# One operand of VectorE's products and one-hot matrices comes from a PSUM bank

**Profile.** The page is one execution under the profiler, slowest core; times in us unless marked ns, Lnnn a source line. Parts: engine busy times, 40 slices in busy tenths (PEclk is TensorE's granted clock), DMA queues, the critical chain, the costliest instruction groups (busy, mean ns, idle before and its releaser), DMA issues. The chain is left out here.

```text
span 3880.5 us, 63162 instructions
## 1 busy us (share of the span) xinstructions
PE 3385.4 (87%) x21285; PEld 2825.5 (73%) x21286; DVE 1781.5 (46%) x3941; ACT 794.6 (20%) x1877; POOL 1924.2 (50%) x1887
## 2 busy tenths in 40 slices
PE   4999999778888888799999999999998499639998
PEld 3888888545555555698989898988988366439998
DVE  5444444467666666544544454544543333201111
ACT  2222222100000000122222222222221133113332
POOL 0000000167777777577777777777776000143232
PEclk8999999889888898788989989889898699769999
DMA  3444444423333333233333333333333511001111
GB/s 134 199 198 196 198 199 199 187 76 96 97 96 97 97 96 98 70 106 99 103 101 101 104 101 104 99 100 103 100 103 87 181 57 57 20 20 54 54 52 39
DMA packets 140549, 415.42 MB, mean 107 GB/s; under 512 B 41794, under 2 KB 66874, under 8 KB 134098
## 3 DMA queue, kind: packets, MB, share of 16 engines
q0 software_dynamic: 88752, 243.07, 21.7%
q1 hardware_dynamic: 51746, 171.74, 11.2%
HBM read 260.04 MB, written 155.57 MB: 107 GB/s over the span
## 5 line engine op out<-in xcount | busy, mean ns | idle before, releaser
L493 POOL DMA_INDIRECT g_queries_rows<-table,k_idxT x980 | 1089.0, 1111 | 325.4 <-issue 288.3
L493 POOL DMA_INDIRECT g_keys_rows<-table,k_idxT x588 | 615.9, 1047 | 252.3 <-issue 171.2
L522 PE MATMUL g_queries_sum<-g_queries_hot,g_queries_rows 128*128 128x64 f32 x3920 | 507.7, 286 | 94.6 <-DMA g_queries_rows<-table,k_idxT 84.5
L522 PEld LDWEIGHTS g_queries_sum<-g_queries_hot,g_queries_rows 128*128 128x128 f32 x3920 | 488.3, 203 | 108.8 <-issue 102.0
L437 PE MATMUL r_acc<-r_w_high,r_xT 128*128 128x512 f32 x1960 | 538.2, 393 | 11.4 <-DVE r_xT L390 11.4
L816 ACT COPY q_fT<-q_turned 128x512 f32<-128x512 f32 x441 | 255.7, 587 | 978.4 <-PE q_turned L925 978.3
L937 PE MATMUL q_y<-k_mom,q_fT 128*128 128x66 f32 x3136 | 435.7, 285 | 0.0
L437 PEld LDWEIGHTS r_acc<-r_w_high,r_xT 128*128 128x128 f32 x1960 | 365.3, 188 | 85.8 <-issue 11.7
L937 PEld LDWEIGHTS q_y<-k_mom,q_fT 128*128 128x128 f32 x3136 | 410.4, 204 | 17.0 <-issue 17.0
L522 PEld LDWEIGHTS g_keys_sum<-g_keys_hot,g_keys_rows 128*128 128x128 f32 x2352 | 303.7, 209 | 152.9 <-issue 135.5
L522 PE MATMUL g_keys_sum<-g_keys_hot,g_keys_rows 128*128 128x64 f32 x2352 | 323.1, 296 | 101.5 <-DMA g_keys_rows<-table,k_idxT 76.6
(11 more groups left out here) (243 smaller groups left out, 3974.1 us busy)
## 6 DMA issues: line engine op xcount, KB each, us to landing
table<-k_aggT SPq DMA_DIRECT2D x49, 2560.0 KB, 7.5
g_queries_rows<-table,k_idxT POOLq DMA_INDIRECT x980
rows<-n_both SPq DMA_DIRECT2D x7, 1792.0 KB, 6.4
g_keys_rows<-table,k_idxT POOLq DMA_INDIRECT x588
k_wd<-in_L_ffn_Wd_dram POOLq DMA_DIRECT2D x8, 1024.0 KB, 19.5
x<-q_res SPq DMA_DIRECT2D x49, 128.0 KB, 2.0
n_both<-x SPq DMA_DIRECT2D x7, 896.0 KB, 5.1
r_x<-in_x_dram POOLq DMA_DIRECT2D x48, 128.0 KB, 2.3
```

Source lines behind the costliest of these rows:

```text
L493: self.nc.gpsimd.indirect_dma_start(self.rows[:, j, t, :], None, self.table, bass.IndirectOffsetOnAxis(ap=self.keep.idxT[:, col:col + 1], ...
L522: last = self.nc.tensor.matmul(self.sum[:, j % 2, k * WIN:(k + 1) * WIN], self.rows[:, j, t, k * P:(k + 1) * P], self.hot[:, j, t, :], sta ...
```

**Starting point.**

| what | value |
|---|---|
| median of 3 runs | 3880.79 us (3876.03 to 3885.76) |
| the profiled execution, its own time | 3882.18 us |
| its span | 3880.5 us |
| TensorE busy | 3385.4 us (87%) |
| VectorE busy | 1781.5 us (46%) |
| ScalarE busy | 794.6 us (20%) |
| GpSimd busy | 1924.2 us (50%) |
| DMA, mean over the span | 107 GB/s |

**Reference program.**

```python
xn = layernorm(x)                                   # 6250 x 256
# graph part: 200,000 edges, 20 relations
h_all = einsum('ni,rio->nro', xn, weight)           # 6250 x 20 x 256, the "table"
agg = segment_sum(h_all[edge_src, rel] * norm, edge_dst)   # here dst-sorted node = src of the input
# attention part, 8 heads of 32
q, k, v = split(xn @ Wqkv.T + bqkv)
qn, kn = normalize(q * s) * (s * temperature), normalize(k) * s
v1 = concat([1, v]) / N
y = 0.5 * einsum('bhni,bhnj,bhije->bhne', qn, qn, einsum('bhni,bhnj,bhne->bhije', kn, kn, v1))
y += s**2 * (qn @ (kn.T @ v1)) + s**4 * sum(v1)
y = y[..., 1:] / y[..., :1]
x1 = x + relu(agg) + y @ Wproj.T + bproj
# then layernorm, gate, and one of eight experts for each node
```

**Modification.** A PSUM bank, `Beside`, holds a second copy of the scaled keys or queries (with the wrapped shifts), the row of offsets and, copied each tile, the norms of the tile's edges. The products read one operand from the SBUF copy and the shifted one from the bank. The first one-hot operation reads the offsets, and the second the norms, from the bank. The eight banks are shared out anew: in the keys' loop the projection and the sums share two banks, with the new waits this needs, and in the queries' loop the transposed output and the projected output share one bank.

```diff
 class Gather:
-        self.sum = s.ps(f"{k}_sum", [P, 2, 512])
+        self.beside = None
+        if own_banks:
+            banks = s.ps(f"{k}_sum", [P, 2, 512])
+            self.sums = [banks[:, j % 2, 0:KC * WIN] for j in range(per)]
...
     def vector_hot(...):
+        offsets, norms = self.keep.offsets[:], cols(self.keep.nrmT)
+        if self.beside is not None:
+            offsets = self.beside.offsets
+            self.nc.vector.tensor_copy(self.beside.norms, self.keep.nrmT[:, self.cols(at)]).then_inc(self.norms_ready, 1)
+            norms = self.beside.norms.rearrange("p (c o) -> p c o", o=1).broadcast_to(shape)
         after(v, self.summed, self.per * (i - 1))
-        self.nc.vector.tensor_tensor(hot, self.keep.offsets[:].rearrange("p (o w) -> p o w", o=1).broadcast_to(shape),
+        self.nc.vector.tensor_tensor(hot, offsets.rearrange("p (o w) -> p o w", o=1).broadcast_to(shape),
                                      cols(self.keep.winT), ALU.is_equal).then_inc(self.equal_ready, 1)
         if between:
             between()
+        if self.beside is not None:
+            v.wait_ge(self.norms_ready, i + 1)
         v.wait_ge(self.equal_ready, i)
-        self.nc.vector.tensor_tensor(hot, hot, cols(self.keep.nrmT), ALU.mult).then_inc(self.hot_ready, 1)
+        self.nc.vector.tensor_tensor(hot, hot, norms, ALU.mult).then_inc(self.hot_ready, 1)
...
+class Beside:
+    def __init__(self, s, name, per):
+        self.bank = s.ps(name, [P, 512])
+        self.z = self.bank[:, 0:HEADS * DW].rearrange("p (h d) -> p h d", d=DW)
+        self.offsets = self.bank[:, HEADS * DW:HEADS * DW + WIN]
+        self.norms = self.bank[:, HEADS * DW + WIN:HEADS * DW + WIN + per * GE]
+
+    def vector_fill(self, nc, g, v, keep):
+        nc.vector.tensor_copy(self.offsets, keep.offsets[:]).then_inc(g.norms_ready, 1)
+        v.wait_ge(g.norms_ready, 1)
...
-def pair_features(nc, out, z, hp, ready):
-    a = z[:, 2 * hp:2 * hp + 2, :]
-    part = a.ap[0]
-    shifted = bass.AP(a.tensor, a.offset, [part, (DW, 2), (1, SHIFTS), (1, D)])
-    plain = bass.AP(a.tensor, a.offset, [part, (DW, 2), (0, SHIFTS), (1, D)])
+def pair_features(nc, out, z, zs, hp, ready):
+    a, b = z[:, 2 * hp:2 * hp + 2, :], zs[:, 2 * hp:2 * hp + 2, :]
+    shifted = bass.AP(b.tensor, b.offset, [b.ap[0], (DW, 2), (1, SHIFTS), (1, D)])
+    plain = bass.AP(a.tensor, a.offset, [a.ap[0], (D, 2), (0, SHIFTS), (1, D)])
...
-    nc.vector.tensor_tensor(out[:, :, 0:D], z[:, :, 0:D], z[:, :, SHIFTS:DW], ALU.mult).then_inc(ready, 1)
-    nc.vector.tensor_copy(out[:, :, D:RES], z[:, :, 0:D]).then_inc(ready, 1)
+    nc.vector.tensor_tensor(out[:, :, 0:D], z, zs[:, :, SHIFTS:DW], ALU.mult).then_inc(ready, 1)
+    nc.vector.tensor_copy(out[:, :, D:RES], z).then_inc(ready, 1)
...
 def moments(nc, keep, g):
-        proj = s.ps("m_proj", [P, 512])
+        turn = s.ps("m_turn", [P, 2, 512])
+        proj = turn[:, 0, :]
+        g.sums = [turn[:, (j + 1) % 2, 0:KC * WIN] for j in range(GPT_KEYS)]
         acc = s.ps("m_acc", [P, HP + 1, 512])
+        g.beside = beside = Beside(s, "m_beside", GPT_KEYS)
...
-                for a, n in ((0, D), (D, SHIFTS)):
-                    last = nc.vector.scalar_tensor_tensor(out=kd[:, :, a:a + n], in0=heads(kv[:, 0:C], D)[:, :, 0:n],
+                for out, n in ((kd[:], D), (beside.z[:, :, 0:D], D), (beside.z[:, :, D:DW], SHIFTS)):
+                    nc.vector.scalar_tensor_tensor(out=out, in0=heads(kv[:, 0:C], D)[:, :, 0:n],
...
             def project(t):
                 pe.wait_ge(x_ready, t)
                 after(pe, kv_ready, t - 1)
+                after(pe, g.added, GPT_KEYS * (t - 3) + 2)
...
                     if hp == 0 and not is_last(i):
                         project(i + 1)
+                    if hp == 1 and not is_last(i):
+                        pe.wait_ge(kv_ready, i + 1)
                     if hp < g.per:
                         g.tensor_sum(pe, i, hp)
...
 def readout(nc, keep, table, x, x1):
-        oTp = s.ps("q_oTp", [P, 512])
-        out = s.ps("q_out", [P, 512])
+        both = s.ps("q_out", [P, 512])
+        oTp, out = both[:, 0:C], both[:, C:2 * C]
+        g.beside = beside = Beside(s, "q_beside", GPT_QUERIES)
...
-                for a, n in ((0, D), (D, SHIFTS)):
-                    nc.vector.tensor_tensor(qd[:, :, a:a + n], heads(q[:], D)[:, :, 0:n],
+                for out, n in ((qd[:], D), (beside.z[:, :, 0:D], D), (beside.z[:, :, D:DW], SHIFTS)):
+                    nc.vector.tensor_tensor(out, heads(q[:], D)[:, :, 0:n],
                                             scaled.broadcast_to([P, HEADS, n]), ALU.mult).then_inc(qd_ready, 1)
...
             def turn_output(i):
                 pe.wait_ge(o_ready, i)
                 after(pe, oT_ready, i - 1)
+                after(pe, res_ready, i - 1)
```

More of the change, by code:

```diff
@@ L447, with __init__ @@
 class Gather:
-    def __init__(self, nc, s, keep, table, first, per, tag, counted=0):
+    def __init__(self, nc, s, keep, table, first, per, tag, counted=0, own_banks=True):
         self.nc, self.keep, self.table, self.first, self.per = nc, keep, table, first, per
         self.counted = counted
+        self.beside = None
         k = f"g_{tag}"
         self.rows = s.sb(f"{k}_rows", [P, per, GE, C])
-        self.where = s.sb(f"{k}_where", [P, per, GE], I32)
         self.hot = s.sb(f"{k}_hot", [P, per, GE, WIN])
         self.node_regs = [nc.vector.alloc_register(f"{k}_node{j}") for j in range(per)]
-        self.sum = s.ps(f"{k}_sum", [P, 2, 512])
-        self.where_ready, self.pool_go = s.sem("where_ready"), s.sem("pool_go")
+        if own_banks:
+            banks = s.ps(f"{k}_sum", [P, 2, 512])
+            self.sums = [banks[:, j % 2, 0:KC * WIN] for j in range(per)]
         self.equal_ready = s.sem("equal_ready")
+        if counted:
+            self.where = s.sb(f"{k}_where", [P, per, GE], I32)
+            self.where_ready, self.pool_go = s.sem("where_ready"), s.sem("pool_go")
+        else:
+            self.norms_ready = s.sem("norms_ready")
         self.gathered = s.sems("gathered", per)
@@ L521, in tensor_sum @@
             for k in range(KC):
-                last = self.nc.tensor.matmul(self.sum[:, j % 2, k * WIN:(k + 1) * WIN],
+                last = self.nc.tensor.matmul(self.sums[j][:, k * WIN:(k + 1) * WIN],
                                              self.rows[:, j, t, k * P:(k + 1) * P], self.hot[:, j, t, :],
@@ L531, in vector_add @@
         self.nc.vector.tensor_tensor(self.keep.aggT[:, :, bass.ds(node, WIN)], self.keep.aggT[:, :, bass.ds(node, WIN)],
-                                     self.sum[:, j % 2, 0:KC * WIN].rearrange("p (k w) -> p k w", w=WIN),
+                                     self.sums[j].rearrange("p (k w) -> p k w", w=WIN),
                                      ALU.add).then_inc(self.added, 1)
+class Beside:
[7 more added lines that the diff above has]
+        v.wait_ge(g.norms_ready, 1)
 def heads(a, n):
@@ L554, in pair_features, with rest_features @@
                             plain, shifted, ALU.mult).then_inc(ready, 1)
-def rest_features(nc, out, z, ready):
-    nc.vector.tensor_tensor(out[:, :, 0:D], z[:, :, 0:D], z[:, :, SHIFTS:DW], ALU.mult).then_inc(ready, 1)
-    nc.vector.tensor_copy(out[:, :, D:RES], z[:, :, 0:D]).then_inc(ready, 1)
+def rest_features(nc, out, z, zs, ready):
+    nc.vector.tensor_tensor(out[:, :, 0:D], z, zs[:, :, SHIFTS:DW], ALU.mult).then_inc(ready, 1)
+    nc.vector.tensor_copy(out[:, :, D:RES], z).then_inc(ready, 1)
 def root_inverse(nc, step, inv, sd, ss):
@@ L579, in moments @@
         ss, sd, inv = (s.sb(f"m_{n}", [P, HEADS]) for n in ("ss", "sd", "inv"))
-        kd = s.sb("m_kd", [P, HEADS, DW])
+        kd = s.sb("m_kd", [P, HEADS, D])
         kk = s.sb("m_kk", [P, PAIRS])
@@ L630, in norm @@
                 after(v, v_ready, HP * (t - 1))
-                nc.vector.tensor_tensor(kv[:], proj[:], keep.bias_qkv[:, C:3 * C], ALU.add).then_inc(kv_ready, 1)
+                nc.vector.tensor_tensor(kv[:], proj, keep.bias_qkv[:, C:3 * C], ALU.add).then_inc(kv_ready, 1)
                 v.wait_ge(squared, t)
@@ L637, in norm @@
                 scaled = inv[:].rearrange("p (h o) -> p h o", o=1)
-                for a, n in ((0, D), (D, SHIFTS)):
-                    last = nc.vector.scalar_tensor_tensor(out=kd[:, :, a:a + n], in0=heads(kv[:, 0:C], D)[:, :, 0:n],
-                                                          scalar=2.0 * SC, in1=scaled.broadcast_to([P, HEADS, n]),
-                                                          op0=ALU.mult, op1=ALU.mult)
-                    last.then_inc(kd_ready, 1)
+                for out, n in ((kd[:], D), (beside.z[:, :, 0:D], D), (beside.z[:, :, D:DW], SHIFTS)):
+                    nc.vector.scalar_tensor_tensor(out=out, in0=heads(kv[:, 0:C], D)[:, :, 0:n],
+                                                   scalar=2.0 * SC, in1=scaled.broadcast_to([P, HEADS, n]),
```

(32 more changed lines are left out.)

**Predicted.** It took GpSimd's gathers to bound both loops, with TensorE taking over the queries' after the change. Savings of 49 us (keys) and 98 us (queries) sum to 147, giving 3735 us, in 8 of 10 cases 3670 to 3815.

**After the run.** The kernel now needs 5.3% less time.

The changed kernel took 3675.26 us (median of 4 runs, 3668.76 to 3676.03) beside 3879.91 us before (now a median of 4 as well): a ratio of 0.9468, 95% interval 0.9451 to 0.9484, or 205 us less. The profiled execution's span is 3673.1 us, against 3880.5.

The account below looks back on a forecast made before the run.

Parts of the forecast that it names:

- What sets the pace: Both loops: GpSimd's gathers keep time, 20 to a queries' tile of 28.3 us and 12 to a keys' tile of 16.2.
- The mechanism: Both loops: products of two SBUF operands hold GpSimd off; a gather starting with one takes 1.98 us, undisturbed 0.95.
- The rival: Both loops: DMA rings, not VectorE, stretch the gathers; VectorE's extra 0.7 us a tile gives 3950 us; no separate chance given.
- A fifth of the stretch would stay: Both loops: scaling and small operations still read two SBUF operands, so gathers need 25.7 and 15.2 us a tile.
- The keys' loop: Keys' tiles go from 16.2 to 15.2 us, some 49 us saved in 49 tiles.
- The queries' loop: TensorE, busy 26.3 us a tile, takes over from the gathers: 2.0 us a tile, 98 us saved in 49 tiles.
- VectorE's extra work fits: Keys' loop: VectorE's 11.1 us a tile, about 0.7 more for the second copy, and the norms still fit.
- The bank waits are on work done well before: Shared PSUM banks: the new waits are on work done well before; no size given.

**Why the change made the kernel 5.3% faster, and what the prediction missed.**

The kernel went from 3879.91 to 3675.26 us, 205 less. The main cause, outright: GpSimd's indirect gathers set the pace of both loops, and a gather that starts while VectorE runs an operation with two SBUF operands is held until about that operation's end. With one operand in PSUM (the memory into which TensorE writes its sums) it isn't. The gather's mean fell from 1.11 us (queries) and 1.05 us (keys) to 0.95. With banks, waits and copies of the change kept but all operands read from SBUF, the kernel took 0.9944 of the time before, where the change has 0.9468.

- **What sets the pace.** The prediction read it from gathers issued back to back with 0.30 us between them. Right: after the change the tiles take 15.0 and 25.1 us, 12 and 20 times 1.25 us.
- **The mechanism.** It was inferred from a single gather of 1.98 us beside a product of 1.23 us. Right, and the traces' gathers, sorted by the VectorE operation in which they start, make it sharper: it counts only in what operation a gather starts, and how much of it is left (the products before held the queries' gathers that started in them by 0.44 us in the mean, with one operand in PSUM by 0.00). The rival, that the stretch comes from the DMA rings, is out: the rings' work is the same (88752 packets in GpSimd's DMA queue before and after) and the stretch is gone. With only the one-hot matrices reading from PSUM the ratio was 0.9767, with only the products 0.9682.
- **A fifth of the stretch would stay** for the small operations that keep two SBUF operands, making gathers of 15.2 and 25.7 us a tile. This missed by a little: the mean gather is 950 and 954 ns against 946 for an undisturbed one, so 0.1 us a tile stayed. These operations take 0.4 us or less, and a gather that starts in one is held 0.03 us in the mean in the queries' loop and 0.13 in the keys'.
- **The keys' loop:** 49 us expected, 54 measured between its first and last gather, as the gathers there lost nearly all of their stretch.
- **The queries' loop:** 98 us expected, 147 measured. This is the mis-sized term: "TensorE is busy 26.3 us a tile, above the gathers, so it takes over". It did not. Its 26.3 us were counted at a granted clock of 0.91, in a loop in which it waited for gathers. As the waits went the clock rose to 0.95 and the busy time fell to 24.6 us a tile (490.96 us x 20 / 399), below the gathers' 25.1. With two gathers a tile left out it had no waits at all, the clock stood at 1.00 and a tile took 23.4 us. The prediction said that the clock may rise a little, gave it no number and took 26.3.
- **VectorE's extra work fits.** Right, nearly: its 31.6 us more of busy time is not seen by itself in tiles that take their gathers' time. It costs a little through the gathers, as the keys' scaling holds those that start in it: 588 gathers 8 ns over the undisturbed 946 are some 5 us.
- **The bank waits are on work done well before.** Not quite: in the keys' loop, where the projection and the sums share two banks, TensorE's weight loads wait for VectorE's addition. The lists of waits (us in total, times, longest) before, 1050 to 1600 us, and after, 1050 to 1450 us, have:

```profile
PEld g_keys_sum L522 <- DVE k_aggT L531: 6.1, 3, 2.1
```

```profile
PEld m_turn L535 <- DVE k_aggT L544: 33.9, 18, 2.1
```

  That is 1.3 us a tile, where it was 0.2, in a loop where TensorE has slack: the tile is still 15.0 us.

So the predicted 3735 us, with 3670 to 3815 as its range, was 60 us high, and 49 of them lie in that one term. The measured time is only just inside the range.

What stays open: the rearranged kernel with all operands in SBUF was still 0.6% (some 20 us) faster than the one before on the same chip. Gathers that start at other moments, shorter by 33 ns in the queries' loop and longer by 38 in the keys', account for 10 us of it; no run isolates the edit that moved them, and the rest is not explained.

**What to carry to other kernels.**

Where GpSimd's queue sets the pace, look at the tail of its operations, not the median, and at what VectorE runs at their starts: the cost of a VectorE operation with two SBUF operands then lies in another engine's row. Moving one operand to PSUM left that operation's own time as it was and took the stretch away; long operations are the ones worth moving; those of 0.4 us held the gathers that started in them by 0.03 to 0.13 us in the mean. And a TensorE busy time that was read beside waits, at a granted clock under 1.00, isn't its floor: here the product of busy time and clock, 26.3 x 0.91 = 24.0 us, was much nearer to the 23.4 us that it needed without waits than the 26.3 us read.

**What the runs showed of the hardware.**

- A gather that starts inside a VectorE operation with two SBUF operands is longer by what is left of the operation less 0.13 us (0.11 to 0.14 for every held gather of the two loops). One with 0.67 us of a product left took 1.48 us, one that started 0.07 us after a product 1.98. One that had started before the operation did isn't stretched: in the trace before, 137 gathers into which a product or a one-hot operation fell took at most 0.952 us.
- When both start nearly together the gather goes first: in the queries' loop before, all eight gathers that started within 0.042 us after a product or a one-hot operation took 0.94 to 0.95 us, and the operation was 0.04 to 0.07 us longer instead (a product 1.267 to 1.287 us).
- VectorE's 128x1024 fp32 product takes 1223 ns from two SBUF operands and 1216 with one in PSUM; 128x1280 with a broadcast operand 1496 and 1489. A scaling of 128x256 that writes to the bank takes 425 to 426 ns, into SBUF 425 to 427; the one of 128x128 takes 295 to 303 into the bank and 284 to 285 into SBUF.
- TensorE's work for one queries' tile took 26.3 us busy at a mean granted clock of 0.91, 24.6 at 0.95 and 23.4 at 1.00: nearly in proportion to the clock (26.3 x 0.91 = 24.0, 24.6 x 0.95 = 23.4). The clock did not follow the idle time alone: with only the products reading from PSUM it was 0.96 with TensorE idle for 6% of the stretch, before 0.91 with 7%, and in the changed kernel 0.95 with 2%.
